# Self-attention of a decoder layer from two float16 parts of queries, keys, values and probabilities

## What was changed

Queries, keys, values and transposed probabilities are each kept as a float16 high part and a float16 low part (the rest), and each float32 product becomes three float16 products (high·high, high·low, low·high). Scales that are powers of two, found at run time from the norms of the weights, keep the parts in range. ScalarE writes the high part, VectorE subtracts it and writes the low part. The value products now come two groups behind the transposes.

```diff
+                    def high_qk(n):
+                        cols = slice(n // 2 * BANK, (n // 2 + 1) * BANK)
+                        act.wait_ge(qk_rotated, 2 * (n + 1))
+                        nc.scalar.activation(qk_parts[n % 2][0][:, :, cols], turned[n % 2][:], ACT.Copy,
+                                             scale=part_unit[:, n % 2:n % 2 + 1]).then_inc(qk_high, 1)
...
+                            high_qk(n)
                             act.wait_ge(v_full, n + 1)
...
+                            nc.scalar.activation(v_parts[0][:, 2 * n:2 * n + 2, :], v_ps[n % 2][:].rearrange("p (t d) -> p t d", t=2),
+                                                 ACT.Copy, scale=part_unit[:, 2:3]).then_inc(v_high, 1)
...
+                    def part_units():
+
+                        dve.wait_ge(norms_full, 1)
+                        nc.vector.tensor_reduce(wa_norm[:, 0:2], even_ps[1][:].rearrange("p (j d) -> p j d", j=2), AX.X, ALU.max)
+                        nc.vector.tensor_reduce(wa_norm[:, 2:3], odd_ps[1][:, 0:D], AX.X, ALU.max).then_inc(norms_read, 1)
+                        dve.wait_ge(norm_root_ready, 1)
+                        v_steps.then(nc.vector.tensor_scalar(wa_norm[:], wa_norm[:], PART_LEAST, None, ALU.max))
+                        v_steps.then(nc.vector.reciprocal(part_unit[:], wa_norm[:]))
+                        v_steps.then(nc.vector.tensor_scalar(part_unit[:], part_unit[:], PART_TOP, None, ALU.mult))
+                        bits = part_unit[:].bitcast(I32)
+                        v_steps.then(nc.vector.tensor_scalar(bits, bits, EXPONENT, None, ALU.bitwise_and))
+                        v_steps.then(nc.vector.reciprocal(part_back[:], part_unit[:]))
+                        nc.vector.tensor_scalar(exp_scale[:], part_back[:, 0:1], part_back[:, 1:2], float(D) ** -0.5, ALU.mult, ALU.mult).then_inc(units_ready, 1)
+
+                    def low_qk(n):
+                        cols = slice(n // 2 * BANK, (n // 2 + 1) * BANK)
+                        high, low = qk_parts[n % 2]
+                        dve.wait_ge(qk_high, n + 1)
+                        for c in range(CH):
+                            nc.vector.scalar_tensor_tensor(low[:, c, cols], turned[n % 2][:, c, :], part_unit[:, n % 2:n % 2 + 1], high[:, c, cols],
+                                                           ALU.mult, ALU.subtract).then_inc(qk_low, 1)
+
+                    def low_v(n):
+                        high, low = v_parts
+                        dve.wait_ge(v_high, n + 1)
+                        nc.vector.scalar_tensor_tensor(low[:, 2 * n:2 * n + 2, :].rearrange("p t d -> p (t d)"), v_ps[n % 2][:], part_unit[:, 2:3],
+                                                       high[:, 2 * n:2 * n + 2, :].rearrange("p t d -> p (t d)"), ALU.mult, ALU.subtract).then_inc(v_copied, 1)
+
                     norm(0)
+                    dve.wait_ge(wa_loaded, 16)
+                    nc.vector.tensor_tensor(wa_square[:], wa_sb[:], wa_sb[:], ALU.mult).then_inc(squares_ready, 1)
                     norm(1)
+                    part_units()
                     norm(2)
...
                         if n >= 2:
-                            dve.wait_ge(qk_rotated, 2 * (n - 1))
+                            low_qk(n - 2)
+                            dve.wait_ge(qk_low, CH * (n - 1))
                         dve.wait_ge(qk_full, n + 1)
...
+                        if n >= 2:
+                            low_v(n - 2)
                         if n in (4, 5):
...
+                    for n in range(2 * QB - 2, 2 * QB):
+                        low_qk(n)
+                        low_v(n)
...
+                            pe.wait_ge(squares_ready, 1)
+                            for c in range(CH):
+                                nc.tensor.matmul(even_ps[1][:], ones_f[:], wa_square[:, c, 0:2, :].rearrange("p j d -> p (j d)"), start=c == 0, stop=c == CH - 1)
+                            for c in range(CH):
+                                last = nc.tensor.matmul(odd_ps[1][:, 0:D], ones_f[:], wa_square[:, c, 2, :], start=c == 0, stop=c == CH - 1)
+                            last.then_inc(norms_full, 1)
...
-                            nc.tensor.matmul(s_ps[:, cols], q[:, 0, :], kT[:, 0, cols], start=True, stop=False)
...
-                            last = nc.tensor.matmul(s_ps[:, cols], q[:, 1, :], kT[:, 1, cols], start=False, stop=True)
+                            for c in range(CH):
+                                q = [part[:, c, i * P:(i + 1) * P] for part in (q_high, q_low)]
+                                nc.tensor.matmul(s_ps[:, cols], q[0], k_high[:, c, cols], start=c == 0, stop=False)
...
+                                nc.tensor.matmul(s_ps[:, cols], q[0], k_low[:, c, cols], start=False, stop=False)
+                                last = nc.tensor.matmul(s_ps[:, cols], q[1], k_high[:, c, cols], start=False, stop=c == CH - 1)
...
-                            last = nc.tensor.matmul(o_ps[i % 2][:, 0:D], probsT[0:k, g % 4, n * P:(n + 1) * P], v_sb[0:k, j, :],
-                                                    start=j == 0, stop=final and n == len(tiles) - 1)
+                            for p, v in ((0, 0), (0, 1), (1, 0)):
+                                last = nc.tensor.matmul(o_ps[i % 2][:, 0:D], probsT[p][0:k, g % 4, n * P:(n + 1) * P], v_parts[v][0:k, j, :],
+                                                        start=j == 0 and (p, v) == (0, 0), stop=final and n == len(tiles) - 1 and p == 1)
...
-                        if g:
-                            values(g - 1)
-                    values(len(groups) - 1)
...
+                        if g >= 2:
+                            values(g - 2)
+                    for g in range(len(groups) - 2, len(groups)):
+                        values(g)
...
+                    def high(g):
+                        act.wait_ge(tp_full, g + 1)
+                        if g >= 4:
+                            act.wait_ge(pv_done, g - 3)
+                        n = len(groups[g][1]) * P
+                        nc.scalar.activation(probsT[0][:, g % 4, 0:n], tp[g % 2][:, 0:n], ACT.Copy).then_inc(tp_high, 1)
...
+                    def low(g):
+                        dve.wait_ge(tp_high, g + 1)
+                        n = len(groups[g][1]) * P
+                        nc.vector.tensor_tensor(probsT[1][:, g % 4, 0:n], tp[g % 2][:, 0:n], probsT[0][:, g % 4, 0:n], ALU.subtract).then_inc(tp_low, 1)
...
+                        mine = groups_of(i)
+                        for g in mine:
+                            if g == mine.start and i + 1 < TILES:
+                                row_max(i + 1)
+                            low(g)
+                            if i and g == min(mine.start + 1, mine.stop - 1):
+                                residual(i - 1)
```

More of the change, by code:

```diff
@@ L45 @@
 C_UNIT = 32768.0
+PART_TOP = 32768.0
+PART_LEAST = 1e-12
+PROB_LOG = 14.0 * 0.6931471805599453
 F32 = mybir.dt.float32
@@ L133, in build @@
         with ExitStack() as attn:
-            qT = sb(attn, "qT", [P, CH, T])
-            kT = sb(attn, "kT", [P, CH, T])
-            v_sb = sb(attn, "v_sb", [P, TILES, D])
+            qk_parts = [[sb(attn, f"{name}T_{part}", [P, CH, T], FP16) for part in ("high", "low")] for name in "qk"]
+            v_parts = [sb(attn, f"v_{part}", [P, TILES, D], FP16) for part in ("high", "low")]
+            part_unit = sb(attn, "part_unit", [P, 3])
+            part_back = sb(attn, "part_back", [P, 3])
+            exp_scale = sb(attn, "exp_scale", [P, 1])
             w1f = sb(attn, "w1f", [P, CH * F])
@@ L151, in build @@
                 wabs = sb(st, "wabs", [P, 2])
+                turned = [sb(st, f"turned{i}", [P, CH, BANK]) for i in range(2)]
+                wa_square = sb(st, "wa_square", [P, CH, 3, D])
+                wa_norm = sb(st, "wa_norm", [P, 3])
                 tp = [ps(st, f"tp1_{i}", [P, BANK]) for i in range(2)]
@@ L173, in build @@
                 wsum_ready = sem("wsum_ready")
+                squares_ready = sem("wa_squares")
+                norms_full = sem("wa_norms_full")
+                norms_read = sem("wa_norms_read")
+                norm_root_ready = sem("wa_norm_root")
+                units_ready = sem("part_units")
+                qk_high = sem("qk_high")
+                qk_low = sem("qk_low")
+                v_high = sem("v_high")
                 block = st.enter_context(nc.Block())
@@ L209, in _ @@
                     norm_root(1)
+                    act.wait_ge(norms_read, 1)
+                    nc.scalar.activation(wa_norm[:], wa_norm[:], ACT.Sqrt, scale=2.0 * D).then_inc(norm_root_ready, 1)
                     norm_root(2)
+                    act.wait_ge(units_ready, 1)
                     for tb in range(QB):
@@ L217, in _ @@
                             n = tb * 2 + j
+                            high_qk(n)
                             act.wait_ge(v_full, n + 1)
```

(81 more changed lines are left out.)

## The computation

```python
x = x + attn(layernorm(x), Wq, Wk, Wv)          # one head of width 256, changed here
x = x + xattn(layernorm(x), ctx, ctx, mask, ..) # 16 heads, 1601 keys
x = x + ffn(layernorm(x), w1, conv_w, conv_b, w2)

def attn(x, Wq, Wk, Wv):
    Q, K, V = x @ Wq.T, x @ Wk.T, x @ Wv.T
    Qr, Kr = rotate(Q), rotate(K)               # new_even = even*cos - odd*sin; new_odd = even*sin + odd*cos
    scores = Qr @ Kr.T / sqrt(256)
    scores = where(tril(ones((2048, 2048)), k=1), scores, -inf)
    return softmax(scores) @ V
```

## Where the time went without the edit

| | before |
|---|---|
| median of 3 runs | 959.24 us |
| profiled execution, own time | 963.3 us |
| its span | 961.5 us |
| mean granted TensorE clock | 0.948 |
| PE busy | 857.2 us (89%) |
| PEld busy | 377.3 us (39%) |
| DVE busy | 730.3 us (76%) |
| ACT busy | 631.1 us (66%) |
| POOL busy | 194.4 us (20%) |

### Profiler output for the unedited kernel

One profiled execution on the slowest core, in us unless ns is written; L12 is line 12 of the kernel. 1 busy time (PEld: TensorE's weight loads), 2 busy tenths in 40 slices (PEclk: granted clock), 3 DMA queues, 4 the chain that ended last, 5 costly groups with the idle time before them and its releaser, 6 DMA issues. The chain is left out here.

```text
span 961.5 us, 17775 instructions
## 1 busy us (share of the span) xinstructions
PE 857.2 (89%) x7058; PEld 377.3 (39%) x7058; DVE 730.3 (76%) x1373; ACT 631.1 (66%) x1145; POOL 194.4 (20%) x245
## 2 busy tenths in 40 slices
PE   5989999997857999999999999999999999757664
PEld 2646666774453222232223223222223222235453
DVE  6644232326647999999999999999999995669873
ACT  1222222221121069999999999999999999946786
POOL 1479300003012000110101010110011000450554
PEclk9979999998987579999999999999999999979998
DMA  9200000000000000000000000000000000000002
GB/s 326 88 0 1 1 1 1 0 1 1 0 1 1 0 2 2 2 2 2 2 2 2 2 2 2 3 2 2 2 2 2 2 2 2 1 1 1 1 12 77
DMA packets 8561, 13.29 MB, mean 14 GB/s; under 512 B 989, under 2 KB 6814, under 8 KB 8222
## 3 DMA queue, kind: packets, MB, share of 16 engines
q1 hardware_dynamic: 8334, 11.36, 3.5%
q10 hardware_dynamic: 144, 0.79, 0.2%
HBM read 9.92 MB, written 2.10 MB: 12 GB/s over the span
## 5 line engine op out<-in xcount | busy, mean ns | idle before, releaser
L1182 DVE TENSOR_REDUCE part_max<-m_ps 128x1 f32<-128x512 f32 x768 | 464.8, 679 | 11.2 <-PE m_ps L1266 9.0
L1156 ACT ACTIVATE xprobs<-xs_ps 128x512 f32<-128x512 f32 x805 | 429.0, 597 | 27.1 <-PE xs_ps L1290 13.6
L1301 PE MATMUL xo_ps<-xprobs,values_sb 128*32 128x256 f32 (+1 forms) x3328 | 268.2, 393 | 15.6 <-ACT outT L1137 6.8
L1266 PE MATMUL m_ps<-key_feats,q_feats 50*128 50x512 f16 x768 | 250.7, 402 | 2.2 <-ACT q_feats L1121 1.1
L1290 PE MATMUL xs_ps<-q_feats,key_feats 52*128 52x512 f16 x805 | 243.0, 386 | 0.3 <-ACT xprobs L1156 0.3
L1301 PEld LDWEIGHTS xo_ps<-xprobs,values_sb 128*32 128x32 f32 (+1 forms) x3328 | 67.5, 108 | 155.2 <-ACT xprobs L1156 131.3
L1290 PEld LDWEIGHTS xs_ps<-q_feats,key_feats 52*128 52x128 f16 x805 | 53.2, 95 | 167.1 <-ACT xprobs L1156 135.9
L455 ACT ACTIVATE probsT<-tp 128x512 f32<-128x512 f32 (+3 forms) x34 | 18.7, 550 | 114.2 <-PE tp L403 114.2
L462 DVE TENSOR_REDUCE neg_max<-s_ps 128x1 f32<-128x129 f32 (+15 forms) x16 | 20.7, 1292 | 84.9 <-PE s_ps L395 84.9
L414 PE MATMUL o_ps<-v_sb,probsT 128*128 128x256 f32 x302 | 75.3, 386 | 0.0
L1266 PEld LDWEIGHTS m_ps<-key_feats,q_feats 50*128 50x128 f16 x768 | 52.2, 94 | 35.6 <-DVE part_max L1182 32.0
(11 more groups left out here) (198 smaller groups left out, 995.1 us busy)
## 6 DMA issues: line engine op xcount, KB each, us to landing
x_sb<-x_dram SPq DMA_DIRECT2D x4, 512.0 KB, 9.0
out_dram<-x_sb SPq DMA_DIRECT2D x8, 256.0 KB, 2.1
ctx_sb<-ctx_in_dram SPq DMA_DIRECT2D x1, 1536.0 KB
cos_sb<-cos_dram SPq DMA_DIRECT2D x4, 256.0 KB, 8.9
sin_sb<-sin_dram SPq DMA_DIRECT2D x4, 256.0 KB, 8.5
w1f<-w_dram SPq DMA_DIRECT2D x1, 1024.0 KB, 10.2
w2f<-w_dram SPq DMA_DIRECT2D x1, 1024.0 KB, 11.8
q_feats<-max_rows SPq DMA_DIRECT2D x64, 2.0 KB
```

Source lines behind the costliest of these rows:

```text
L1156: nc.scalar.activation(probs[n % 2][0:keys, h, :], score_bank(r, k, h)[0:keys, :], ACT.Exp, scale=1.0 / GAIN).then_inc(exps_done, 1)
L1182: nc.vector.tensor_reduce(parts[:, t, h, c:c + 1], bank[:], AX.X, ALU.max).then_inc(max_read, 1)
L1266: last = nc.tensor.matmul(bank[:], q_feats[r % GROUPS][half, h // 2, t * P:(t + 1) * P], key_feats[half, pair, c * BANK:(c + 1) * BANK], s ...
L1301: last = nc.tensor.matmul(o_ps[h * 32:(h + 1) * 32, cols], values_sb[0:keys, k, g * HG + h, :], probs[n % 2][0:keys, h, cols], start=k == ...
```

## Measured

Run time stayed within half a per cent, up by 0.44%.

The kernel after the change takes 965.98 us (median of 20 runs, 964.98 to 970.47), the kernel before 963.63 us beside it (median of 20, 958.38 to 968.49). The ratio is 1.0044, with a 95% interval of 1.0028 to 1.0059: slower by 0.4%.

What follows compares the result with a forecast made beforehand. Self-attention was taken as bound by TensorE; 959 us, less 24 saved in the second stage, plus 11 lost in the first, gave 946 us, 8 times in 10 between 936 and 957.

Steps and rivals of the forecast that it cites:

- the 959 us that the sum started from: Whole kernel before the change: the time from which 24 us were subtracted and to which 11 us were added.
- The second stage: Scores and value products of self-attention: three float16 products cost three quarters, 123 us become 92; 7 taken back, 24 saved.
- The longer chain: First rows of second stage: transposes to low part, scores to exponentials, less covered by TensorE; within the 7 us taken back.
- VectorE's share of the first stage: First stage: 24 more VectorE operations of about 0.65 us, 16 us in all; TensorE waits 4 us for products and evictions.
- The prediction's waits for the low parts of the values: First stage: further waits for low parts of values, 1.5 us.
- The duration of the low parts: First stage: each added VectorE operation takes about 0.65 us.
- The norms: Before the first projections: the norms' float32 matmuls, 1,536 columns, cost 2.6 us.
- The tail: End of the first stage: the last keys must be parted after the rotation, about 3 us.
- The strongest way to the other side: Every row waits for the chain scores to low part: second stage saves only 8 us, first loses 16; 967 us.
- Its first-stage term: First stage in the strongest way to the other side: a loss of 16 us.

## Looking back

### Why the prediction was wrong

The prediction said 946 us, 1.4% faster, from 24 us saved in the second stage and 11 us lost in the first. Measured are 965.98 against 963.63 us, a ratio of 1.0044 (1.0028 to 1.0059). Of the 20.0 us between 946 and 965.98, 14.7 us are the first stage, which lost 25.7 us and not 11. The kernel before ran 4.6 us above the 959 us that the sum started from, what lies behind self-attention took 2.4 us more than the sum has, and the second stage gave 1.7 us more than was forecast.

**The main cause.** The change moved the limit of the first stage from TensorE to VectorE, by the order of VectorE's program and by its load. There the kernel lost 25.7 us (the scores start at 87.6 instead of 61.9 us), as much as the second stage gained. Three parts of this are shown by runs:

- Order: VectorE wrote the low part of the values behind the low parts of queries or keys and behind four products of the rotation, and TensorE's next value matmuls wait for it, 14.6 us in sum. With the low part of the values first the scores start 7.8 us earlier and the kernel takes 958.53 us.
- GpSimd's adds of the rotation hold up VectorE's low parts of queries and keys: 18.6 us for 16 operations. With GpSimd's adds cut to one column, and the values first, they take 11.2 us, and the scores start another 7.8 us earlier, at 72.0 us; the kernel takes 950.25 us. The 7.8 us hold the shorter adds too.
- The scales: with constants in place of the norms the scores start 6.6 us earlier, in a run of its own.

These make 22.2 us if they are added, though the last was measured without the other two, and the second holds work of GpSimd that the kernel before has too, so that this is no exact division of the loss. The remaining 3.5 us, among them the low parts' own time at the end of the stage, were not measured by themselves.

**The second stage: right in step and size.** The step was that float16 products cost a quarter of a float32 matmul each, so that three cost three quarters, and that 7 of 31 us would be lost to short matmuls and longer chains. A float16 product of 512 columns takes 0.22 us from start to start, against 0.86 us for the float32 matmul, one of 256 columns 0.11 us, and the stage went from 155.8 to 130.1 us, 25.7 us less against 24 predicted. The longer chain shows as said: TensorE's scores waited 9.2 us in seven waits for the exponentials, against 2.2 us in two before. The size has some luck in it: in the six experiments this stage, with the same code, took 129.8 to 133.9 us. The Trainium skill, "FP8 and Floating Point Precision", TensorE Precision Notes, puts float32 at four passes through the array. By that, three passes for four would be 31 us less here, an estimate; the trace agrees with the rate, 0.22 against 0.86 us.

**VectorE's share of the first stage: the step that failed.** Its 24 new operations were taken at 0.65 us each, 16 us in all, and only 4 us of it as waits of TensorE. They took 24.5 us, and of the 54 us from 33 to 87 us VectorE was busy 43.6 and TensorE only 36.3; before the change TensorE had been busy without a gap from 30 to 60 us. The term was sized on one engine's free time, and the chain was not followed: one value matmul needs a bank that VectorE frees only after an operation for which GpSimd and ScalarE must have finished. With the low part of the values first VectorE was still busy 39.49 of the 40 us from 30 to 70 us. The prediction's waits for the low parts of the values, 1.5 us, were 14.6 us in the trace.

**The duration of the low parts.** 0.65 us was about right for an operation that reads PSUM (0.74 us). For two tensors in SBUF it is about right only while GpSimd makes no adds (0.74 us). The Trainium skill, "SBUF — State Buffer", Who interferes with whom, says that a VectorE instruction with two SBUF inputs contends with a GpSimd instruction that reads SBUF, that such contention is an exclusive lock on a shared pair of ports, and that a VectorE instruction with at most one SBUF input, outside the faster two-port modes, is free of it. The traces agree: the rotation's products, with one operand in PSUM, kept 0.68 us throughout, the low parts of queries and keys took 0.74 to 1.75 us, and an operation on a single column up to 1.3 us beside GpSimd's add of 1.27 us.

**The norms: mis-sized.** They were priced at 2.6 us of TensorE's time. TensorE did lose 2.7 us, but leaving them out brought the scores forward by 6.6 us. VectorE's part of them, 1.75 us for the squares and the chain of maxima and reciprocals, stood ahead of all its later work: without it the first product of the rotation starts 5.4 us earlier.

**The tail: too large as it stands, and no term of its own.** Some 3 us more were expected for parting the last keys. TensorE's last value matmuls end at 84.1 us and the scores start at 87.6 us, 3.6 us later, against 1.8 us in the kernel before (60.1 and 61.9 us), so 1.8 us more. But this gap holds whatever VectorE still has to do: with the low part of the values first it was 9.9 us.

**The strongest way to the other side** was named with the wrong place: it put the loss into the second stage, with only 8 us saved there. Its first-stage term, 16 us, was nearer to the measured 25.7 us than the 11 us of the forecast.

**What an earlier start is worth.** Not all that the first stage gives back reaches the end. With only the low part of the values put first the scores start 7.8 us earlier, but the second stage ends 5.2 us earlier (212.5 against 217.7 us): it took 132.7 us instead of 130.1. In the first three stretches of 10 us of the stage TensorE's granted clock was 0.50, 0.50 and 0.93 there, against 0.59, 0.83 and 1.00 in the kernel after; with GpSimd's adds cut to one column besides, where the stage took 133.9 us, it was 0.50, 0.67 and 0.69. Why the clock rose later in some runs stays open.

**What stays open.** From the last value product to the end the kernel after takes 746.5 us and the kernel before 743.8 us, with the same code. Over the runs of this study this rest lay between 743.3 and 746.8 us, also with kernels that differ only in the first stage: 743.4 us with only the low part of the values put first, 746.1 us with the low parts of queries and keys made from one tensor in SBUF, without the subtraction. So these 2.7 us, which are the whole difference of the spans, can't be put down to the change by these runs. Most of them lie in the feed-forward: from the start of its first matmul to that of its last it is 101.2 us in the kernel before and 103.5 us in the kernel after, and 100.7 and 103.0 us in the two runs just named.

### What to carry to other kernels

Work that is taken off the bounding engine in one stage may have to be prepared by another engine in the stage before, as here: add up that engine's time there, with the work it already has, and follow which buffer the first engine waits for. An operation that frees a PSUM bank belongs ahead of those that wait for a third engine. Before VectorE gets operations on two SBUF tensors, look whether GpSimd works on SBUF at the same time, and price them by rows taken beside it.

### What the runs showed of the hardware that was not expected

- VectorE on two SBUF tensors and GpSimd's `tensor_tensor` hold each other up, by as much as a whole instruction. An operation of 512 columns takes 0.74 us alone and up to 1.75 us beside the other; one of a single column 0.21 us alone and up to 1.31 us. GpSimd's add of 512 columns goes from 1.27 to 1.72 us, one of a single column from 0.19 to 0.71 us. VectorE's operations with one operand in PSUM are not touched: the products stay at 0.68 us, the low part of the values at 0.74 us.
- `tensor_scalar` from float32 in SBUF to float16, 512 columns, takes 0.475 us alone but up to 1.495 us beside GpSimd, although it reads one tensor.
- After an idle time of 4.09 us, TensorE's granted clock from 45 to 50 us is 0.50, the lower of its levels (1.2 GHz), and eight value matmuls take 3.78 us; the eight from 39.39 us took 1.99 us. So this wait cost more than its length. The shorter one of 1.81 us before 39.39 us did not: the clock from 35 to 45 us is 0.98.
